# Stage two of a graph network: the message kept in the PSUM bank of its rows

## What was changed

`join2` writes its sum into the PSUM bank from which it reads the rows, `relu2` works in place there, and `scan2` reads that bank. The two SBUF buffers `msg` are gone, and so is the wait of `join2` for the scan that read them. TensorE's first write to the bank for chunk c now waits until the scan of chunk c-2 is done, where it waited for the join of chunk c-2.

```diff
-        msg = sb("msg", [P, 2, CH])
...
             def relu2(i, k):
                 c = RING2 * i + k
                 act.wait_ge(pre_ready, c + 1)
-                nc.scalar.activation(msg[:, k % 2, :], msg[:, k % 2, :], ACT.Relu).then_inc(relued, 1)
+                nc.scalar.activation(bank[2 + k % 2], bank[2 + k % 2], ACT.Relu).then_inc(relued, 1)
...
                 dve.wait_ge(summed, c + 1)
                 dve.wait_ge(filled2, c + 1)
-                if not peeled or k >= 2:
-                    dve.wait_ge(scanned2, c - 1)
-                nc.vector.tensor_tensor(msg[:, k % 2, :], fill[:, k % 2, :], bank[2 + k % 2], ALU.add
+                nc.vector.tensor_tensor(bank[2 + k % 2], fill[:, k % 2, :], bank[2 + k % 2], ALU.add
                                         ).then_inc(pre_ready, 1)
...
-                nc.vector.tensor_tensor_scan(scan[:, k % 2, :], same2[:, bass.ds(CH * c, CH)], msg[:, k % 2, :],
+                nc.vector.tensor_tensor_scan(scan[:, k % 2, :], same2[:, bass.ds(CH * c, CH)], bank[2 + k % 2],
                                              scan[:, (k + 1) % 2, CH - 1:CH], ALU.mult, ALU.add
                                              ).then_inc(scanned2, 1)
...
                 if not peeled or k >= 2:
-                    pe.wait_ge(pre_ready, c - 1)
+                    pe.wait_ge(scanned2, c - 1)
                 nc.tensor.matmul(bank[2 + k % 2], w1[:, 2, :], edges[:, k4, :], start=True, stop=False)
...
-            pe.wait_ge(pre_ready, NCH)
+            pe.wait_ge(scanned2, NCH)
             pe.wait_ge(copied2, NCH)
```

## What the kernel has to compute

```python
h = relu(layernorm(x))
x = x + L0(h, src, dst)            # stage one: a segment maximum over the edges
h = relu(layernorm(x))
# stage two, row = dst, col = src
msg_in = concat([h[row], h[col], edge_attr, u[0]])
messages = relu(msg_in @ W1.T + b1)                 # 53125 x 128
aggregated = segment_sum(messages, row)             # 3125 x 128
x = x + relu(concat([h, aggregated, u[0]]) @ W2.T + b2)
```

## Baseline

| what | before |
|---|---|
| median of three runs | 1070.47 us (1063.67 to 1073.11) |
| the profiled execution: its own time / its span | 1069.1 us / 1067.3 us |
| PE (TensorE) busy | 927.8 us (87%) |
| DVE (VectorE) busy | 788.5 us (74%) |
| POOL (GpSimd) busy | 792.1 us (74%) |
| ACT (ScalarE) busy | 230.3 us (22%) |
| mean DMA rate over the span | 168 GB/s |

### Profiler output for the unedited kernel

How to read it: one execution, slowest core, us unless ns; L and a number is a source line. 1 busy time by engine, 2 the same in 40 slices (tenths; PEclk the granted TensorE clock), 3 DMA queues, 4 the chain that set the end, 5 groups by cost and what they waited for, 6 DMA issues and landing times.

```text
span 1067.3 us, 21098 instructions
## 1 busy us (share of the span) xinstructions
PE 927.8 (87%) x7044; PEld 706.3 (66%) x7044; DVE 788.5 (74%) x1001; ACT 230.3 (22%) x431; POOL 792.1 (74%) x789
## 2 busy tenths in 40 slices
PE   6599999999999999383699988988898999889865
PEld 6478888888888888272476655656565666656553
DVE  7577777777777776473898778778877888888823
ACT  4011111111111111032232222322222232223210
POOL 5767777777777777577777777777777777777744
PEclk8789999999999999677799999999999999999975
DMA  4964343434344432256576666667666666666522
GB/s 121 216 183 146 125 134 125 144 118 141 125 134 131 138 127 74 72 164 234 173 234 215 202 207 202 214 197 211 215 204 206 206 213 205 212 209 211 172 72 82
DMA packets 130352, 179.09 MB, mean 168 GB/s; under 512 B 52649, under 2 KB 64030, under 8 KB 130198
## 3 DMA queue, kind: packets, MB, share of 16 engines
q1 hardware_dynamic: 83798, 99.59, 28.8%
q0 software_dynamic: 24064, 38.25, 15.3%
q10 hardware_dynamic: 22464, 40.90, 10.3%
HBM read 104.79 MB, written 73.91 MB: 167 GB/s over the span
## 4 chain that ended last, share of the span: by engine, by line
PE 56%; DMA 19%; POOL 11%; issue 7%; DVE 3%; SPq 2%; ACT 1%; POOLq 0%; DVEq 0%; ACTq 0%
PE ps L1163 20%; DMA rows<-b_tab,pick 13%; PE ps L1185 9%; POOL rows L533 8%; PE ps L1311 7%; PE ps L1277 3%; PE ps L1273 3%; DMA pick<-in_src 3%; PE ps L1194 2%; DMA place<-same_dram 2%; POOL place L549 2%; PE ps L1293 2%; PE ps L1108 2%; PE ps L1268 2%; PE ps L1175 2%
## 5 line engine op out<-in xcount | busy, mean ns | idle before, releaser
L533 POOL DMA_INDIRECT rows<-b_tab,pick x365 | 400.4, 1097 | 111.2 <-issue 94.2
L492 POOL DMA_INDIRECT rows<-p_tab,pick x312 | 302.1, 968 | 104.4 <-issue 94.2
L1163 PEld LDWEIGHTS ps<-same 128*128 128x128 bf16 x2600 | 214.7, 98 | 23.5 <-issue 23.0
L1163 PE MATMUL ps<-same 128*128 128x192 bf16 x2600 | 226.8, 248 | 0.6 <-DVE bias_y L831 0.6
L1311 PE MATMUL ps<-place,p_out 128*128 128x384 bf16 x1275 | 223.9, 326 | 0.0
L984 DVE TENSOR_TENSOR_SCAN fill<-same,fill,ps 128x512 f32<-128x512 f32 (+1 forms) x104 | 133.1, 1280 | 81.2 <-PE ps L1268 81.1
L789 DVE TENSOR_TENSOR same<-ps,agg_t 128x6400 bf16<-128x6400 f16 x52 | 180.3, 3467 | 10.8 <-DMA place<-same_dram 10.1
L1311 PEld LDWEIGHTS ps<-place,p_out 128*128 128x128 bf16 x1275 | 120.3, 98 | 70.0
L853 DVE TENSOR_TENSOR_SCAN scan<-place,scan,ps 128x512 f32<-128x512 f32 (+1 forms) x52 | 66.5, 1280 | 96.1 <-PE ps L1178 92.7
L1006 DVE TENSOR_TENSOR_SCAN scan<-same,scan,msg 128x512 f32<-128x512 f32 (+1 forms) x104 | 131.0, 1260 | 0.7 <-ACT msg L653 0.7
L1277 PEld LDWEIGHTS ps<-ident,rows 128*128 128x128 f32 x365 | 42.5, 141 | 116.5 <-DMA rows<-b_tab,pick 95.0
(11 more groups left out here) (135 smaller groups left out, 903.0 us busy)
## 6 DMA issues: line engine op xcount, KB each, us to landing
seed_rows<-seeds SPq DMA_DIRECT2D x52, 512.0 KB
edges<-in_edge_t SPq DMA_DIRECT2D x104, 256.0 KB, 3.6
seeds<-seed_rows SPq DMA_DIRECT2D x104, 256.0 KB, 3.9
sum_rows<-back ACTq DMA_DIRECT2D x104, 256.0 KB, 2.4
max_rows<-back ACTq DMA_DIRECT2D x52, 256.0 KB, 2.1
rows<-b_tab,pick POOLq DMA_INDIRECT x365
same<-same_dram SPq DMA_DIRECT2D x6, 944.0 KB, 8.0
rows<-p_tab,pick POOLq DMA_INDIRECT x312
```

The lines of the kernel that those rows point to most:

```text
L492: nc.gpsimd.indirect_dma_start(out=rows[:, k, j, half * FE:(half + 1) * FE], out_offset=None, in_=p_tab[:, :], in_offset=bass.IndirectOffs ...
L533: nc.gpsimd.indirect_dma_start(out=rows[:, k, j, :], out_offset=None, in_=b_tab[:, :], in_offset=bass.IndirectOffsetOnAxis(ap=pick[:, k, j ...
L1163: last = nc.tensor.matmul(row_ps[:, half * NSPLIT * FE:(half + 1) * NSPLIT * FE], hot_src[:, k % 2, t, half, :], parts[:, t, :], start=(t ...
```

## Expected

GpSimd's gathers were taken to bound stage two, with TensorE next. Gathers would fall 57 us, TensorE follow by at most 46, about 41 counted, from about 1070 to 1029 us, 8 times in 10 between 1017 and 1046 us.

## Timing with the edit

Run time went down by 4.6%.

| what | before | after |
|---|---|---|
| median | 1068.62 us (10 runs, 1063.67 to 1073.11) | 1019.14 us (10 runs, 1017.13 to 1021.44) |
| the profiled execution: its own time / its span | 1069.1 us / 1067.3 us | 1020.13 us / 1018.4 us |
| PE busy | 927.8 us (87%) | 922.2 us (91%) |
| DVE busy | 788.5 us (74%) | 784.9 us (77%) |
| POOL busy | 792.1 us (74%) | 738.4 us (73%) |

The ratio is 0.9536, 95% interval 0.9516 to 0.9556: the change takes 4.6% off. GpSimd is the only engine whose busy time fell by an amount of that size, by 53.7 us.

What follows compares the result with a forecast made beforehand.

Steps and rivals of the forecast that it cites:

- The main cause: Stage two: the sum scan's two SBUF inputs lengthen gathers, 1.56 beside 0.94 us; a PSUM input ends this.
- The bound on GpSimd: Stage two: 365 gathers take 400.4 us and stand 111.2 us apart, together the whole 511 us of the stage.
- The predicted fall in gather time: Stage two: gathers fall from a mean of 1097 to about 940 ns, 57 us less on the path.
- the cap: Stage two: TensorE can follow only by the 46 us it waited for rows; about 41 of that was counted.
- the slack taken off for three engines near their limits: Stage two: about 41 of 46 us counted, because TensorE, VectorE and GpSimd then all have little slack.
- The new wait of the edge product: TensorE, stage two: costs nothing, since the turning back of chunk c-2 already waited for the same scan.
- The extra on VectorE: Sum scan from PSUM: some 20 ns more (1.28 against 1.26 us), 2 us over 104 chunks.
- The two ways to the other side: Slow PSUM join or scan makes VectorE the limit (slower, 0.03); or the hold has another cause, about 1070 us (within 1%, 0.09).
- The 1085 us given for that case: VectorE becomes the limit through a slow PSUM join or scan: 0.9 us more in each chunk gives about 1085 us.
- The join as the holder of the gathers: Stage two: the join that follows the scan causes the hold, so nothing moves: about 1070 us; within 1% had chance 0.09.

## Afterwards

### Why the prediction was right, and where it fell short

The prediction said that the kernel is bound in stage two by GpSimd's gathers (its indirect DMAs of rows), that the sum scan (VectorE's scan along each segment), with two SBUF inputs, lengthens a gather that starts inside it, that reading the message from PSUM ends this, and that the kernel goes from 1070 to 1029 us (1017 to 1046). It measured 1019.14 us, a ratio of 0.9536 (0.9516 to 0.9556).

The main cause is the one named: the second SBUF input of VectorE's scan held the gathers, and without it their mean fell from 1097 to 949 ns, 54.1 us over 365 gathers. With the sum scan put back to read the message from SBUF (the relu writes it there, the join stays in PSUM), the kernel took 1069.89 us with gathers of 1095 ns; with the scan reading PSUM and the join put back to write SBUF it took 1019.05 us with gathers of 949 ns. With the message all in PSUM and the *other* scan (the one that spreads the target's term) given a second SBUF input, it took 1067.01 us with gathers of 1078 ns. So the time follows where the second input of a scan lies and nothing else of the change. Moving the join was not needed: as the second of these kernels shows, the relu's write to PSUM is enough.

The bound on GpSimd was right: gathers and the gaps between them took 511.6 us before and 457.5 us after (346.3 and 111.2), and the stage, from its first row transpose to its last, shrank by the same 54 us, from 498.3 to 444.1 us. The gathers start 16 us ahead of it in both. The predicted fall in gather time, 57 us from a mean of 940 ns, was close to the measured 54.1 us.

The step that fell short was the cap: it said that TensorE can follow only by the 46 us that it had waited for rows, and took 41 of that. TensorE followed by the whole 54.2 us of the stage; the medians of the whole kernel fell by 49.5 us, and in the profiled executions the changed kernel's stage began 4.9 us later. Its idle time in the stage fell by 45.7 us (498.3 less 450.75 busy before, 444.1 less 442.27 after), which is the 46. But its busy time for the same matmuls fell as well, by 8.5 us: a wait had cost more than its idle time. In the chains, a block of four row transposes took 0.66 us behind a wait before the change and takes 0.44 us in the stream now; 0.22 us for each of the 42 waits of its matmuls would be 9 us (an estimate). And the slack taken off for three engines near their limits was not needed: TensorE is now busy 399.4 of 400 us, VectorE 368, and GpSimd still starts a gather every 1.25 us. Two chunks of TensorE's work (8.58 us) just fit under their seven gathers (about 8.7 us), so nothing of the 54 us was lost.

The new wait of the edge product for the scan, said to be free, was: TensorE's chain after the change has no gap, 8.58 us for two chunks. The extra on VectorE, said to be 2 us, was none: the sum scan takes 1255 ns with the message in PSUM and took 1260 ns with it in SBUF.

The two ways to the other side did not come. Writing the join to PSUM costs 674 against 670 ns, so VectorE did not become the limit. The 1085 us given for that case do not follow from its terms: VectorE's 327.3 us in 400 (82 chunks) are about 4.0 us for each, with 0.9 us more 4.9, and 104 times that is about 510 us, no longer than the gathers took before. The join as the holder of the gathers was ruled out by the first two kernels told above: the loss came back with the join writing PSUM, and stayed away with the join writing SBUF.

With the message in SBUF in every other chunk only, the time was 1023.58 us, far nearer the changed kernel than halfway. A hold costs only if a gather starts in the wrong place, and there they mostly did not: 10 gathers took 1.2 us or more with 52 such scans, against 93 with 104. Why so few did is argued from the timeline and not tested.

### What to carry to other kernels

When an engine is the limit, look at the spread of its instruction times and not only at the mean: gathers of 0.94 us and of 1.2 to 1.9 us side by side meant that something else held them, and the timeline shows what by a constant distance between two ends. Where GpSimd's indirect DMAs set the pace, give VectorE's long instructions at most one SBUF tensor, here by leaving the message in the PSUM bank that it is made in. What is then won is bounded by the next engine; here TensorE's work just fitted under the shortened gathers, so the gain came through whole. Count the waits of that engine as a little more than its idle time.

### What the runs showed of the hardware

- A gather is held near its start, and the scan hardly waits in turn. In the traces of the four kernels with a scan of two SBUF inputs (before the change, the relu writing SBUF, half of the chunks, the hold on the other scan), 97, 97, 19 and 102 gathers were held in such scans (0.97 us or more), and each ended 0.75 to 0.77 us after the end of its scan, whenever it began. Free ones last 0.94 us, so the held point lies about 0.19 us after the gather's start (an estimate, 0.94 less 0.75, if the hold ends with the scan). In the kernel before, gathers that started up to 0.05 us into the sum scan were free, and those from 0.09 to 0.93 us were held. With the free ones that started 0.03 and 0.05 us into it, the scan itself took 1280 and 1307 ns instead of about 1259; where one started 0.10 us ahead of it, it took 1259.
- One SBUF tensor, first or second, did not hold it. The fill scan has its first input in SBUF and its second in PSUM, and a gather inside it took 0.94 us. In the changed kernel a gather that started inside the one-hot comparison (its second input in SBUF, its first in PSUM) took 0.94 us:

```profile
702.61 0.95 DVE L1020 TENSOR_TENSOR p_out<-ps,agg_t 128x1536 bf16<-128x1536 f16 x1
...
702.95 0.94 POOL L532 DMA_INDIRECT rows<-b_tab,pick  x1 [0.30 <-issue]
```

- The Trainium skill, "SBUF — State Buffer", section "Who interferes with whom", says that a VectorE instruction with two SBUF inputs contends with a GpSimd instruction that reads SBUF and that one with at most one, outside the modes that use two ports, does not. The runs agree, with mean gathers of 1095 and 1078 ns in the first case and 949 ns in the second. Section "SBUF: two separate sides" of the same page of the Trainium skill says that whichever starts first has the shared ports for its whole instruction and blocks the other. The traces differ: a gather that started 0.20 us before such a scan lasted on for 0.74 us of it, and the scan was no longer (1.26 us); the most that any scan of these four traces was lengthened is the 0.05 us above.
- ScalarE's relu of 128x512 f32 took 632 ns from SBUF to SBUF, 605 from SBUF to PSUM, 601 from PSUM to SBUF and 587 from PSUM to PSUM. It was off the path in all of them.
